# Whole mixed strips by copies in place, an earlier bf16 warm-up, and statistics and loop end reordered, in an eight-core convolution-attention network

### Which function is being tuned?

```python
x = x + _L0_conv_ref(_gn(x), ...)   # attention over 3x3 windows, 8 heads of 32
x = x + _L1_conv_ref(_gn(x), ...)   # whitening by the batch covariance, plus gates
x = x + _L2_conv_ref(_gn(x), ...)   # mamba scan
x = x + _L3_conv_ref(_gn(x), ...)   # separable convolutions
...
# in _L0_conv_ref
kv = jnp.einsum('cd,bdxy->bcxy', w_kv, x)
k, v = (kv[:, :DIM_HEAD], kv[:, DIM_HEAD:])
sim = jnp.einsum('hld,bdxy->bhlxy', queries * scale, k)
sim_u = _unfold(sim, mask_value, H, W) + rel_pos_bias
attn = jax.nn.softmax(sim_u, axis=3)
v_u = _unfold(v, 0.0, H, W)
out = jnp.einsum('bhljxy,bdjxy->blhdxy', attn, v_u)
out = jnp.einsum('oc,blcxy->bloxy', w_out, out.reshape(b, NUM_Q, HEADS * DIM_HEAD, H, W))
```

### What was edited?

- A mixed block now runs as an A block does, with 128-partition matmuls over two slots and the weights `tapsM`. For that, ScalarE copies partitions 0 to 63 of slot k + 1 over those of slot k (`lower`): 16 copies of 64 x 1024 fp32, each after the A unit that reads the slot, placed between its other tasks. The masked weight copies (`weights_b_act`) are moved to later gaps.
- The second set of softmax sums uses bank 7 instead of 5, and the wait on their evacuation moves from `conv(2)` to `project(2)`.
- The warm-up of TensorE multiplies a zeroed bf16 tile, from GpSimd's first memset on, in place of x in fp32: 12, 11, 4 and 5 matmuls, the last three groups at the arrival of x's parts, and 5 more behind the query product.
- The first statistics, four operations in a row at unit 11, are spread over units 10 to 13; `minus_half` moves from the end of the loop to unit 4. `turn(14)` comes ahead of `normal(15)`.
- On TensorE `project(14)` comes ahead of `turned(0)`, and the last projection and `turned(1)` ahead of the first `product`. `weights_b_pool` moves on GpSimd from behind the loop to the middle of it.

```diff
--- before.py
+++ after.py
@@ -210,6 +210,8 @@
         sel = sb("sel", [P, N8, P], BF16)
         x = sb("x", [P, PAIRS, T])
         xg = sb("xg", [P, HALF])
+        heat = sb("heat", [P, P + HALF], BF16)
+        heat_ready = sem("heat_ready")
 
 
         st = sb("st", [P, PAIRS, 3, 6])
@@ -384,12 +386,18 @@
             eng.dma_start(sel[:, :, :], inp["select"].rearrange("p (n m) -> p n m", n=N8)).then_inc(load_s, 16)
 
 
+        def heated(n, bank):
+
+            for _ in range(n):
+                E.matmul(PS[:, bank, :], heat[:, 0:P], heat[:, P:P + HALF], start=True, stop=True)
+
         def warm_pe(eng):
 
-            for g, n in enumerate(WARM):
+            eng.wait_ge(heat_ready, 1)
+            heated(WARM[0], 5)
+            for g in range(1, PAIRS):
                 eng.wait_ge(load_x[g], 16)
-                for _ in range(n):
-                    E.matmul(PS[:, 5, :], x[:, g, 0:P], x[:, g, 0:HALF], start=True, stop=True)
+                heated(WARM[g], 5)
 
         def keep_warm(n, bank):
 
@@ -403,7 +411,7 @@
             eng.wait_ge(qs_ready, 1)
 
             E.matmul(PS[:, 6, 0:HEADS], A["wk"][0:DH, :], qs[:, :], start=True, stop=True).then_inc(simw_ps, 1)
-            E.matmul(PS[:, 5, :], x[:, 0, 0:P], x[:, 0, 0:HALF], start=True, stop=True)
+            heated(5, 5)
 
         def gn0_dve(eng):
 
@@ -589,12 +597,14 @@
         POOL_HALVES = ((2, 0), (3, 0), (2, 1), (3, 1), (4, 0), (4, 1), (5, 0), (6, 0), (5, 1), (6, 1),
                        (7, 0), (8, 0), (7, 1), (8, 1))
         LAST = len(ORDER) - 1
+        LOWER = ((0, 0, 0), (0, 0, 1), (0, 1, 0), (0, 1, 1), (1, 0, 0), (1, 0, 1), (1, 1, 0), (1, 1, 1),
+                 (2, 0, 0), (2, 0, 1), (2, 1, 0), (2, 1, 1), (3, 0, 0), (3, 1, 0), (3, 0, 1), (3, 1, 1))
         BD = B * DH
         HH = HEADS // 2
         BK_O = 6
         BK_V = (0, 1, 6, 7, 4)
-        BK_D = (3, 5)
-        WARM = (2, 2, 1, 1)
+        BK_D = (3, 7)
+        WARM = (12, 11, 4, 5)
 
         qs = sb0("qs", [DH, HEADS])
         wdt1 = sb0("wdt1", [P, DI])
@@ -639,7 +649,7 @@
         tapsM_ready = sem("tapsM_ready")
         u_dve = sem("u_dve")
         u_pool = sem("u_pool")
-        upper_done = sem("upper_done")
+        lower_ready = sem("lower_ready")
         cv_full = sem("cv_full")
         on_ready = sem("on_ready")
         oT_ready = sem("oT_ready")
@@ -687,6 +697,7 @@
                     v.unsqueeze(1).broadcast_to([P, HH, B, DH]))
 
         def l0_pool(eng):
+            G.memset(heat[:, :], 0.0).then_inc(heat_ready, 1)
             G.memset(es[:, 0:1, :], 0.0)
             G.memset(es[:, E_ROWS - 1:E_ROWS, :], 0.0)
             G.memset(vcm[:, :, 0:1, :], 0.0)
@@ -711,6 +722,8 @@
             xb = xblock(x, slice(0, PAIRS), LAST)
             for blk in range(2, LAST):
                 added(blk)
+                if blk == 4:
+                    weights_b_pool(eng)
                 if blk == 2:
                     eng.wait_ge(shift_ready, 1)
                     ins = G.tensor_tensor(xb, xb, shift[:, :].unsqueeze(2).unsqueeze(3).broadcast_to([P, PAIRS, 2, 2 * W]), ALU.add)
@@ -775,12 +788,43 @@
                     ins = S.activation(tmp[:, blk % TMP_RING, g * P:(g + 1) * P].rearrange("p (s r n) -> p s r n", s=2, r=2),
                                        summed(blk, g), ACT.Identity, bias=shift[:, g:g + 1])
                 ins.then_inc(tmp_ready, 1)
+            def lower(p, hh, s):
+
+
+                k, heads = 2 * p + s, slice(hh * HH, (hh + 1) * HH)
+                slot_ready(eng, k, hh)
+                slot_ready(eng, k + 1, hh)
+                if k != 4:
+                    eng.wait_ge(cv_full, 2 * (0, 0, 1, 1, 4, 4, 4, 6)[k] + hh + 1)
+                if k:
+                    eng.wait_ge(lower_ready, LOWER.index(((k - 1) // 2, hh, (k - 1) % 2)) + 1)
+                S.activation(uS[0:64, k, heads, :].rearrange("p h n -> p (h n)"),
+                             uS[0:64, k + 1, heads, :].rearrange("p h n -> p (h n)"), ACT.Copy).then_inc(lower_ready, 1)
+            for n in LOWER[0:4]:
+                lower(*n)
             eng.wait_ge(load_b, 16)
             eng.wait_ge(shift_ready, 1)
-            for blk in range(LAST):
-                if blk < 6:
-                    weights_b_act(eng, blk)
-                evac_sum(blk)
+            evac_sum(0)
+            for n in LOWER[4:8]:
+                lower(*n)
+            weights_b_act(eng, 0)
+            evac_sum(1)
+            weights_b_act(eng, 1)
+            evac_sum(2)
+            for n in LOWER[8:11]:
+                lower(*n)
+            evac_sum(3)
+            lower(*LOWER[11])
+            weights_b_act(eng, 2)
+            evac_sum(4)
+            for n in LOWER[12:15]:
+                lower(*n)
+            evac_sum(5)
+            lower(*LOWER[15])
+            weights_b_act(eng, 3)
+            weights_b_act(eng, 4)
+            evac_sum(6)
+            weights_b_act(eng, 5)
             turned_evac(eng, 0)
             turned_evac(eng, 1)
 
@@ -853,6 +897,7 @@
                     eng.wait_ge(eS_ready, 1)
                     eng.wait_ge(tapsM_ready, 1)
                     eng.wait_ge(v_act, 3)
+                    eng.wait_ge(vS_ready, 4)
                     groups = ((taps, eS, slice(5, 9), slice(2, 4)), (tapsM, eM, slice(0, 8), slice(4, 8)))
                 for w, e, slots, k in groups:
                     for h in range(HEADS):
@@ -877,30 +922,17 @@
                     eng.wait_ge(v_act, 1)
                 else:
                     eng.wait_ge(vS_ready, 5)
-                    eng.wait_ge(den_ready, 2)
                 first = slots_of(blk)[0]
                 for k in range(first, first + (3 if mixed else 2)):
                     slot_ready(eng, k, hh)
                 bank = 2 * (i % CONV_RING)
                 if mixed:
-
-                    for turn in range(2):
-                        if turn:
-                            eng.wait_ge(upper_done, 2 * (2 * ORDER[blk][1] + hh + 1))
-                        for h in range(HH):
-                            for part in range(2):
-                                rows, r = slice(64 * part, 64 * part + 64), part ^ turn
-                                ins = E.matmul(PS[32 * h:32 * h + 32, bank + r, :], tapsM[rows, hh * HH + h, r, :],
-                                               uS[rows, first + 1 - part:first + 3 - part, hh * HH + h, :],
-                                               start=(turn == 0), stop=(turn == 1), tile_position=(64 * part, 32 * h))
-                                if turn == 0 and h == HH - 1:
-                                    ins.then_inc(upper_done, 1)
-                else:
-                    u_in = uS[:, first:first + 2, :, :]
-                    for r in range(2):
-                        for h in range(HH):
-                            ins = E.matmul(PS[32 * h:32 * h + 32, bank + r, :], taps[:, hh * HH + h, r, :],
-                                           u_in[:, :, hh * HH + h, :], start=True, stop=True, tile_position=(0, 32 * h))
+                    eng.wait_ge(lower_ready, LOWER.index((ORDER[blk][1], hh, 1)) + 1)
+                w, u_in = tapsM if mixed else taps, uS[:, first:first + 2, :, :]
+                for r in range(2):
+                    for h in range(HH):
+                        ins = E.matmul(PS[32 * h:32 * h + 32, bank + r, :], w[:, hh * HH + h, r, :],
+                                       u_in[:, :, hh * HH + h, :], start=True, stop=True, tile_position=(0, 32 * h))
                 ins.then_inc(cv_full, 1)
 
             def project(i):
@@ -911,6 +943,8 @@
                     eng.wait_ge(tmp_ready, blk - 1)
                 if i == 0:
                     eng.wait_ge(vS_ready, 5)
+                if i == 2:
+                    eng.wait_ge(den_ready, 2)
                 o4 = oT[:, i % 2, :].rearrange("p (s g two n) -> p two g s n", s=4, g=PAIRS, two=2)
                 for b2 in range(2):
                     ins = E.matmul(PS[64 * b2:64 * b2 + 64, BK_O + blk % 2, :], A["woT"].rearrange("p (a o) -> p a o", a=2)[:, hh, :],
@@ -927,10 +961,9 @@
                 if i + 2 < UNITS:
                     conv(i + 2)
                 project(i)
+            project(UNITS - 2)
             eng.wait_ge(on_ready, UNITS - 1)
             turned(eng, 0)
-            turned(eng, 1)
-            project(UNITS - 2)
 
         def last_project(eng):
 
@@ -993,28 +1026,28 @@
                 r = rden[:, :, group_of(blk), :]
                 V.reciprocal(r, r).then_inc(rden_ready, 1)
 
-            def stats(part, px):
-
-                for g in range(PAIRS):
-                    ins = V.bn_stats(st[:, g, part, :], x[:, g, px])
-                return ins
+            def stats(part, px, g):
+
+                return V.bn_stats(st[:, g, part, :], x[:, g, px])
             inverse(0)
             for i in range(UNITS):
                 normal(i)
-                if i >= 1:
+                if 1 <= i < UNITS - 1:
                     turn(i - 1)
```

(20 more changed lines are left out.)

### What did one profiled run look like?

One profiled execution on the slowest core, in us unless ns is written; L12 is line 12 of the kernel. 1 busy time (PEld: TensorE's weight loads), 2 busy tenths in 40 slices (PEclk: granted clock), 3 DMA queues, 4 the chain that ended last, 5 costly groups with the idle time before them and its releaser, 6 DMA issues. The chain is left out here.

```text
span 206.5 us, 3095 instructions; the slowest of 8 cores (202.7 to 206.5 us)
## 1 busy us (share of the span) xinstructions
PE 171.9 (83%) x1204; PEld 73.7 (36%) x1204; DVE 145.0 (70%) x224; ACT 87.0 (42%) x166; POOL 85.7 (41%) x58
## 2 busy tenths in 40 slices
PE   1979898999999698898999999495656567989992
PEld 0433452111212115683343443263332334424340
DVE  2783976898989969776412399939999999941701
ACT  2002482533464205441242986647764747503110
POOL 1000079999972027120005508458767666400000
PEclk9997999999999999999999999969999999999999
DMA  8890000000000000000200013100000000000001
GB/s 205 245 286 21 3 0 5 0 5 0 0 3 0 3 0 0 3 0 5 79 24 0 0 38 91 27 0 0 0 0 0 3 0 2 0 0 0 0 0 51
DMA packets 2478, 5.67 MB, mean 27 GB/s; under 512 B 416, under 2 KB 672, under 8 KB 2464
## 3 DMA queue, kind: packets, MB, share of 16 engines
q1 hardware_dynamic: 2384, 5.35, 9.2%
q10 hardware_dynamic: 80, 0.13, 0.2%
HBM read 4.43 MB, written 0.26 MB: 23 GB/s over the span
## 5 line engine op out<-in xcount | busy, mean ns | idle before, releaser
L1646 POOL TENSOR_TENSOR hc<-hS,cs 128x1024 f32<-128x1024 f32 x15 | 35.2, 2353 | 16.8 <-DVE hS L1637 8.0
L698 POOL TENSOR_TENSOR uS<-eS,vS 128x1024 f32<-128x1024 f32 x14 | 27.1, 1975 | 26.1 <-DVE uS L969 26.1
L1637 DVE TENSOR_TENSOR_SCAN hS<-da,PS 128x1024 f32<-128x1024 f32 x16 | 36.6, 2286 | 1.8 <-ACT da L1569 0.4
L1463 PE MATMUL PS<-cst,hc 128*128 128x128 f32 x104 | 15.1, 290 | 15.3 <-POOL hc L1646 15.3
L979 DVE TENSOR_TENSOR on<-PS,rden 128x1024 f32<-128x1024 f32 x16 | 19.5, 1220 | 8.7 <-PE PS L893 5.4
L1576 ACT ACTIVATE cs<-PS 128x1024 f32<-128x1024 f32 x15 | 15.3, 1023 | 18.3 <-PE PS L1457 18.3
L1629 DVE TENSOR_TENSOR PS<-dtu,PS 128x1024 f32<-128x1024 f32 x16 | 19.4, 1211 | 3.6 <-PE PS L1442 3.5
L775 ACT ACTIVATE tmp<-PS,shift 128x128 f32<-128x128 f32 x28 | 8.0, 369 | 28.5 <-PE PS L916 28.5
L1463 PEld LDWEIGHTS PS<-cst,hc 128*128 128x128 f32 x104 | 12.2, 147 | 21.3 <-POOL hc L1646 20.7
L988 DVE STREAM_TRANSPOSE oT<-on 128x1024 f32<-128x1024 f32 x16 | 19.6, 1233 | 0.0
L893 PE MATMUL PS<-uS,tapsM 64*32 64x512 f32 x256 | 17.5, 601 | 1.2 <-PE PS L893 1.2
(11 more groups left out here) (308 smaller groups left out, 258.7 us busy)
## 6 DMA issues: line engine op xcount, KB each, us to landing
x<-in_x SPq DMA_DIRECT2D x3, 512.0 KB, 5.4
x<-in_x SPq DMA_DIRECT2D x2, 256.0 KB, 7.7
cst<-in_consts SPq DMA_DIRECT2D x1, 512.0 KB, 10.6
rope<-in_rope SPq DMA_DIRECT2D x1, 512.0 KB, 4.1
pb<-in_pack_b SPq DMA_DIRECT2D x1, 414.0 KB, 9.8
taps<-in_band SPq DMA_DIRECT2D x1, 256.0 KB, 9.0
sel<-in_select SPq DMA_DIRECT2D x1, 256.0 KB, 10.5
stack<-xhi SPq DMA_DIRECT2D x4, 64.0 KB, 2.0
```

The lines of the kernel that those rows point to most:

```text
L698: G.tensor_tensor(*weighted(k, hh), ALU.mult).then_inc(u_pool, 1)
L1463: ins = E.matmul(PS[:, BK_Y + i // 4, (i % 4) * P:(i % 4 + 1) * P], a[:, i * P:(i + 1) * P], K["ident"], is_transpose=True, start=(first a ...
L1637: V.tensor_tensor_scan(hS[:, n % RING, :], da[:, n % RING, :], banks(b_bank(n)), 0.0, ALU.mult, ALU.add).then_inc(scan_done, 1)
L1646: G.tensor_tensor(hc[:, n % HC_RING, :], hS[:, n % RING, :], cs[:, n % CS_RING, :], ALU.mult).then_inc(hc_done, 1)
```

### How fast was the old version?

| | |
|---|---|
| median of 3 runs | 208.04 us (207.72 to 209.83) |
| the profiled execution | 208.28 us, its span on the slowest core (core 2) 206.5 us |
| spans of the eight cores | 202.7 to 206.5 us |
| mean granted TensorE clock of the cores | 0.982 to 1.000 |
| busy over the span | TensorE 83%, VectorE 70%, ScalarE 42%, GpSimd 41% |
| 0 to 25 us | input loads, first group norm, similarities, values |
| 25 to 80 us | the 16 units |
| 80 to 104 us | covariance, gates, whitening |
| 104 us to the end | mamba scan, last convolutions |

### Faster or slower?

Change in run time: -1.0%.

The changed kernel takes 206.86 us (median of 20 runs) where the kernel before takes 207.91 us (20 runs); the ratio is 0.9895, 95% interval [0.9861, 0.9929], so about 2.2 us less. Each ratio here compares only executions in which neither one die nor the slowest core was held back by more than 1 to 1.5% (11 of these 20), so the longest clock falls and waits are not in it. By the medians of all 20 the gain is 1.05 us. Run again beside the kernel before, the ratio was 0.9905 [0.9854, 0.9955].

A forecast was written before the change was run, and what follows sets the result against it. The prediction took TensorE to set the pace in the loop. Its terms summed to 208.0 - 4.9 + 0.8 = 203.9 us, or 203.6 us with a small chance of a better clock; range 201.6 to 206.2 us.

The forecast's parts named there:

- Whole strips save 0.42 us for each of eight mixed units, 3.3 us on the path: In TensorE's loop, each of 8 mixed units becomes an A unit, 0.42 us less each, about 3.3 us, all on the path.
- Spread statistics and the early small operation: In the loop, spreading wins back part of TensorE's 1.50 us wait, but VectorE has little slack; 0.5 us gained.
- The last projection earlier: At the loop end, the last projection runs before the first product instead of behind it, about 1.1 us sooner.
- the train of products: Behind the loop, late weight copies delay the first transposed block's evacuation; the products then set the group norm, 0.8 us lost.
- ScalarE's copies reach each unit in time: In the loop, 16 ScalarE copies, about 18 us in its gaps, should reach each mixed unit shortly before it is wanted.
- The rival in which they come late for the mixed units: In the loop, late copies cost 8 mixed units 0.7 us each, 5.8 us, about 212.2 us; slower by over 1%: 0.04.
- The warm-up counts for nothing: Ahead of the loop, the warm-up lies under the loads, which set the first stage; nothing counted for it.
- The rest only moves: The scan and everything behind it only move in time; no gain or loss counted.
- The microsecond that fewer clock drops might have added: On the slowest core, fewer clock drops from the warm-up might add a microsecond; a small chance took 203.9 to 203.6 us.

### Why the prediction held in direction and gave twice the gain

The forecast was 203.6 us, 4.4 us less; the measured ratio of 0.9895 makes it 2.2 us less. Two parts carry the measured gain: the 16 units (a unit is half of a block of four image rows), 1.56 us shorter, and the scan, 1.06 us shorter, whose code the change does not touch. Together with 0.22 us behind the units and in the whitening a core at full clock gains 2.84 us, and some 0.6 us of it are missing on the slowest core. The main cause of the missing half is that VectorE could not keep up: with whole strips TensorE waited 1.40 and 0.64 us for it in the loop, behind two small operations that had themselves waited for GpSimd, and moving one of them out of the loop gave 1.40 us back.

**Whole strips save 0.42 us for each of eight mixed units, 3.3 us on the path: mechanism right, worth mis-sized.** The pitch did fall from 3.28 to 2.87 us. Yet with the half tiles put back alone the units took 49.10 instead of 48.60 us, so with everything else as in the changed kernel the strips are worth 0.50 us: 2.1 us of their 3.3 went into longer waits for VectorE, and 0.6 us more were lost behind TensorE's last convolution. Once TensorE needs only 2.87 us a unit, VectorE has little slack beside its division (1.22 us), its transpose (1.23 us) and, in every second unit, a reciprocal (0.51 us). What the strips would be worth with the small operation out of the loop was not run.

**Spread statistics and the early small operation: 0.5 us gained net. This is the step that failed.** The forecast called that operation small by its 64x64 shape. In unit 4 it ran 1.93 us, because it met an operation of GpSimd that began 0.09 us earlier and ended with it, and TensorE then waited 1.40 us. In the kernel before it already took 0.83 to 0.85 us beside GpSimd, but where TensorE did not wait for it. With that one operation moved back behind the loop it took 0.30 us, the units shrank from 48.60 to 47.20 us, and the whole kernel ran at 0.9786 of the time before, by two executions of five. Of the 3.8 us that the forecast gave the units (3.3 and 0.5), 2.2 us are missing. This one operation is 1.4 us of them, and another wait of 0.64 us stood behind a mask operation in unit 5, 1.35 us long beside GpSimd where it was 0.65 us before. Some 0.75 us only changed places: the last division now stands behind a transpose, so the units end later and the stage behind them is shorter. Against these the spreading gained more than was forecast, with 0.31 us of waiting where 1.49 to 1.50 us stood before. On one of 16 cores of the changed kernel the same small operation waited for eight GpSimd operations in a row, 13.97 us, TensorE with it for 13.44 us, and that execution took 218.56 us; no run shows what made it differ.

**The last projection earlier, 1.1 us gained, and the train of products giving 0.8 us back: the gain was right, what is given back was too small.** Counted from the end of TensorE's last convolution, the last addition came 1.14 us earlier, and the group norm's matmul 0.60 us later, so 1.74 us were given back and the net is a loss of 0.60 us. Counted from the last division, which itself came later, the two are 1.85 and 1.74 us. That the train of transposes and products sets this matmul was right: with TensorE's order at the loop end put back alone, it came only 0.16 us later. The forecast passed over one more wait of the kernel before, 0.56 us for VectorE's transpose ahead of the last projection but one.

**ScalarE's copies reach each unit in time: right.** They took 1053 ns each, and no wait of TensorE in the units ended at one. The rival in which they come late for the mixed units did not occur.

**The warm-up counts for nothing: wrong.** At full clock the scan takes 58.26 us with the old warm-up put back and 56.80 with the new one, also when the old kernel gets it (57.86 before). Where it is long, a load of instructions lies in the stretch in which the scan's last operands arrive, which then take up to 3.9 us instead of 2.0. So 1.06 us of the measured gain, nearly half, were not foreseen by any term and are luck. A second part is the clock ahead of the loop. With the old warm-up 5 of 16 profiled cores fell to 1.2 GHz at 14 to 17 us, and in the kernel before the three of them began the loop 1.67 us late (13.28 instead of 11.61 us from the similarities). With the new one it was 3 of 48, while 9 others fell at about 8 to 9 us, whose cost was not measured. With the old warm-up put back alone the whole kernel took 211.52 us by the median, against 208.67 us for the kernel before, but all but one of its eleven executions were over 209.3 us, that one took 206.01 us, and the two parts above do not explain so much; the difference stays open.

**The rest only moves: wrong on the slowest core.** The kernel's time is that of the slowest of eight cores, and the changed kernel has more cores with a fall in the whitening, near 90 us, which costs 3.0 to 3.5 us there and 3.0 to 4.4 us up to the first scan. A mean clock of 0.950 to 0.978 was found in 4 to 5% of the core executions before and in 16 to 27% after. What starts these falls stays open. They were as frequent with the half tiles put back (24%) and with the old order at the loop end (16%), more so with the old warm-up (36%), and they came to the old kernel with the new warm-up (15%), so neither the denser loop nor the warm-up is their one cause. With the small operation late 5% of 40 had such a clock and another 12% a lower one, which is too few and too mixed to lay it on that wait. The microsecond that fewer clock drops might have added did not come.

In sum: 1.56 in the units, 0.22 behind them and 1.06 in the scan, less 0.6 for the clock falls, give the 2.2 us; the 0.6 is the difference of the sum to the measured ratio and was not measured by itself. By the medians of all 20 executions of each kernel, in which long falls and waits weigh more, the gain is only 1.05 us.

### What carries over to other kernels?

Shortening the pace-setting engine's step is worth only as much as the next engine's slack: add up what the second engine does in each step, before and after, including the odd operations put between. A `tensor_scalar` of VectorE from SBUF to SBUF, however small, can cost a whole GpSimd operation when one is running, and here once cost eight; the mask product of two SBUF tiles waited too, the transposes did not. Put such an operation where GpSimd is idle, or where nothing waits for it, and take its duration from the trace, with what GpSimd did beside it, rather than from its shape. And when a kernel's time is the slowest of many cores, compare stages on cores at full clock first, then count the clock falls apart from them.

### What did the runs show of the hardware?

- One 64x64 fp32 `tensor_scalar` on VectorE took 0.29 to 1.94 us, by how much of a GpSimd operation was left when it began, and once 13.97 us behind eight of them; it ended 0.04 to 0.05 us after GpSimd's each time. A 128x256 product of two SBUF tiles took 0.37 us with GpSimd idle and 0.64 to 1.67 us beside it. Transposes of 128x1024 took 1.20 to 1.25 us, beside GpSimd and without it.
- A load of 0.02 MB of instructions among four 64 KB transfers went with landings of up to 3.9 us instead of 2.0 in 64 of 64 core executions. Where TensorE waited for those transfers, in 16 of them, the scan was 1.06 to 1.46 us longer at the least. The Trainium skill, page "Runtime: NRT & Kernel Launch", section "Instruction fetch mechanics", says that crossing a block of instructions is mostly hidden; here the load coincided with a wait on the path, and the measurement decides.
- A stretch at 1.2 GHz of 3.4 us ahead of the loop cost 1.67 us; stretches of 6.8 and 10.2 us in the whitening cost 3.0 to 3.5 us there and up to 4.4 us by the first scan.
- On one core TensorE's clock fell to 1.2 GHz inside a wait of 13.44 us, so the long execution began with the wait and not with the clock.
- The same stage on eight cores at full clock repeats within 0.05 us, so a difference of 0.2 us in one stage can be read from a single execution, while the kernel's own time, as the slowest of eight, needs many.
